# Writing out the step loop of three engines in a CIN recommender kernel

### What does this kernel compute?

```python
e = jnp.stack([tbl_f[ids[:, f]] for f in range(32)], axis=1)      # (1024, 32, 32)
x0, prev, outs = e, e, []
for W in (filter_0, filter_1):                                     # (1024, 128) and (4096, 128)
    z = jnp.einsum('bhd,bmd->bhmd', x0, prev).reshape(b, h * m, d)
    prev = jax.nn.relu(jnp.einsum('bpd,pn->bnd', z, W))
    outs.append(prev)
z = jnp.sum(jnp.concatenate(outs, axis=1), axis=-1)                # (1024, 256)
h = jnp.concatenate([z, dense_ctx], axis=1)
h = jnp.maximum(h @ W_top1 + b_top1, 0.0)                          # 272 -> 512
h = jnp.maximum(h @ W_top2 + b_top2, 0.0)                          # 512 -> 256
y = h @ W_top3
```

### What does the change do?

The three calls of `run_steps` on GpSimd, ScalarE and VectorE become plain Python loops over all 70 steps (-4 to 65), with `inner` false everywhere. Their programs then have no hardware loop, no backward branch and no register in a wait or an address; every number is a constant. What each step computes and waits for stays the same, as do TensorE's loop and SyncE's program.

```diff
@@ -308,7 +308,8 @@
-            run_steps(pool, step, 16, 16, 48)
+            for i in range(-4, BLOCKS + 2):
+                step(i, i, False)
@@ -385,7 +386,8 @@
-            run_steps(act, step, 16, 16, 48)
+            for i in range(-4, BLOCKS + 2):
+                step(i, i, False)
@@ -568,7 +570,8 @@
-            run_steps(dve, step, 16, 16, 48)
+            for i in range(-4, BLOCKS + 2):
+                step(i, i, False)
```

### What does the profiler show before the change?

How to read it: one execution, slowest core, us unless ns; L and a number is a source line. 1 busy time by engine, 2 the same in 40 slices (tenths; PEclk the granted TensorE clock), 3 DMA queues, 4 the chain that set the end, 5 groups by cost and what they waited for, 6 DMA issues and landing times.

```text
span 1745.3 us, 32809 instructions
## 1 busy us (share of the span) xinstructions
PE 1651.5 (95%) x7080; PEld 1321.4 (76%) x7080; DVE 1531.1 (88%) x4742; ACT 1365.3 (78%) x4502; POOL 1333.7 (76%) x1036
## 2 busy tenths in 40 slices
PE   0299999999999999999999999999999999999998
PEld 0268788887887788788877888888888878888863
DVE  1249999999999999999989999999999999899884
ACT  1298888888888888888868888888888888888850
POOL 7688888888887888888878888878888876666530
PEclk9999999999999999999999999999999999999999
DMA  3467666776676667767756766776677666766430
GB/s 105 138 146 162 156 139 156 159 161 133 155 161 156 132 155 163 159 133 158 163 119 157 162 136 154 160 160 133 157 162 160 134 154 154 162 130 156 85 73 0
DMA packets 131701, 248.76 MB, mean 143 GB/s; under 512 B 24129, under 2 KB 53057, under 8 KB 131426
## 3 DMA queue, kind: packets, MB, share of 16 engines
q0 software_dynamic: 45056, 138.44, 43.5%
q1 hardware_dynamic: 86498, 109.02, 19.9%
HBM read 100.57 MB, written 12.59 MB: 65 GB/s over the span
## 4 chain that ended last, share of the span: by engine, by line
PE 91%; DVE 2%; POOL 2%; issue 1%; ACT 1%; DMA 1%; SPq 0%; DVEq 0%; ACTq 0%
PE bank L591 30%; PE bank L592 29%; PE bank L593 29%; POOL rows L236 2%; DVE chain L483 1%; ACT work L349 1%; PE bank L667 1%; PE bank L611 1%; DVE run L517 1%; DVE run L543 0%; PE bank L659 0%; PE bank L657 0%; PE bank L658 0%; DMA base<-turned 0%; POOL pair_lo L248 0%
## 5 line engine op out<-in xcount | busy, mean ns | idle before, releaser
L349 ACT ACTIVATE work<-bank,x_rows 128x128 f32<-128x128 f32 x4096 | 1150.0, 389 | 250.4 <-PE bank L593 243.3
L483 DVE SCALAR_TENSOR_TENSOR chain<-bank,x_rows,chain 128x128 f32<-128x128 f32 x3072 | 850.1, 342 | 56.1 <-PE bank L593 47.4
L591 PE MATMUL bank<-w_h,cur_h 128*128 128x512 f32 x2048 | 807.9, 394 | 13.4 <-DVE chain L483 10.1
L592 PE MATMUL bank<-w_h,cur_l 128*128 128x512 f32 x2048 | 798.8, 390 | 0.0
L593 PE MATMUL bank<-w_l,cur_h 128*128 128x512 f32 x2048 | 798.5, 390 | 0.0
L591 PEld LDWEIGHTS bank<-w_h,cur_h 128*128 128x128 f32 x2048 | 384.9, 188 | 126.3 <-DVE chain L483 38.8
L593 PEld LDWEIGHTS bank<-w_l,cur_h 128*128 128x128 f32 x2048 | 385.0, 188 | 81.2
L592 PEld LDWEIGHTS bank<-w_h,cur_l 128*128 128x128 f32 x2048 | 385.3, 188 | 76.0
L262 POOL TENSOR_TENSOR scaled_sum<-work 128x512 f32<-128x512 f32 x256 | 341.1, 1332 | 72.8 <-ACT work L349 64.5
L248 POOL TENSOR_TENSOR pair_lo<-pair_z,pair_hi 128x1024 fp32r<-128x1024 f32 x128 | 328.9, 2570 | 63.6 <-ACT pair_hi L328 36.9
L483 DVE SCALAR_TENSOR_TENSOR chain<-bank,x_rows,scaled_sum 128x128 f32<-128x128 f32 x1024 | 286.1, 342 | 62.6 <-PE bank L593 58.0
(11 more groups left out here) (54 smaller groups left out, 590.0 us busy)
## 6 DMA issues: line engine op xcount, KB each, us to landing
work<-work POOLq DMA_DIRECT2D x256, 512.0 KB, 4.9
rot<-turned SPq DMA_DIRECT2D x256, 256.0 KB, 4.7
base<-turned SPq DMA_DIRECT2D x64, 256.0 KB, 4.6
turned<-columns SPq DMA_DIRECT2D x256, 32.0 KB
last_hl<-turned SPq DMA_DIRECT2D x128, 64.0 KB, 4.3
rows<-tbl,ids_now POOLq DMA_INDIRECT x256, 4.3
turned<-columns SPq DMA_DIRECT2D x256, 16.0 KB
work<-w SPq DMA_DIRECT2D x1, 2048.0 KB, 9.3
```

The lines of the kernel that those rows point to most:

```text
L349: mul = act.activation(scaled[:, d, g, N * j:N * j + N], bank[:, U_SCALED[q], N * j:N * j + N], ACT.Copy, scale=x_rows[:, r % 8, f, d:d + 1])
L483: dve.scalar_tensor_tensor(chain[:, d, j, :], bank[:, U_CHAINED[GROUPS * d + g], N * j:N * j + N], x_rows[:, slot % 8, GROUP * (GROUPS + g ...
L591: pe.matmul(acc, wh, hi, start=start, stop=False)
L592: pe.matmul(acc, wl, hi, start=False, stop=False)
```

### How fast was the old version?

| what | value |
| --- | --- |
| median of 3 runs | 1744.23 us (1743.28 to 1744.66) |
| profiled execution: its own time, its span | 1748.27 us, 1745.3 us |
| TensorE matmul busy | 1651.5 us (95%), 7080 recorded |
| VectorE, ScalarE, GpSimd busy | 1531.1 (88%), 1365.3 (78%), 1333.7 us (76%) |
| share of the chain that ended last | TensorE 91%, VectorE 2%, GpSimd 2%, "issue" 1% |
| instruction queue 14 | 136 packets, 1.11 MB |

### What did the forecast say?

TensorE was taken to bound the steps, its matmuls almost without a gap. Removing VectorE's backward branch near 884 us was to save 6.5 us (3.3 idle, about 3.2 low clock): 1744.2 - 6.5 = 1737.7 us, range 1734.5 to 1741.0 us.

### Did it help?

Change in run time: -0.28%.

The changed kernel took 1739.87 us (median of 10 runs, 1738.46 to 1741.58) against 1744.45 us for the kernel before (median of 10 runs): a ratio of 0.9972, with a 95% interval of 0.9963 to 0.9982. That is 4.6 us less. The two traces lie further apart: 1745.3 us before and 1737.0 us after, 8.3 us. The executions of one kernel spread over some 2 to 3 us, and the profiled execution of before was among its slower ones; its own time, 1748.27 us, is above all ten timed runs, while the profiled execution after took 1739.24 us. So the traces say where the time went, and the timed runs how much of it there is.

A forecast was written before the change was run, and what follows sets the result against it.

The forecast's parts named there:

- the backward jump in the middle of VectorE's loop: Near 884 us, between the loop's two turns: VectorE stands still 1.98 and 3.52 us, TensorE idles 3.29 us; 6.5 us gain.
- The price of that place: Two stretches around the loop's edge: 29 matmul records missing at 0.225 us, 6.5 us: 3.3 idle, about 3.2 low clock.
- the jump costs because of the code fetched behind it: VectorE's stops of 1.98 and 3.52 us near 884 us, read as jump to the loop's first instruction and code fetching.
- Straight code is fetched in time: Steps already written out run at the same 113 records a stretch, so written-out code was expected to bring no fetch stalls.
- The rival: Longer code fetched late, two TensorE stalls of 6.5 us in 32 newly written steps: about 1751 us; slower by over 0.2%: 0.03.
- nothing else of the change lies on the path: Outside the loop's edge, cheaper waits on registers only shorten engines that have spare time; no gain counted.

### Why was the prediction right, and where its reasoning was not?

The prediction was 1737.7 us, from 6.5 us of gain at one place, the backward jump in the middle of VectorE's loop; measured were 1739.87 us and a ratio of 0.9972, 4.6 us of gain. The direction was right and the time lies within the range given, 1734.5 to 1741.0 us. One step of the reasoning failed.

**The main cause was named: VectorE's stop at its far backward jump.** Before the change VectorE stood still for 1.98 us and again for 3.52 us around 884 us, where its loop of 16 steps starts its second turn, and TensorE was idle for 3.29 us behind it. With VectorE's program alone written out the kernel took 1736.46 us against 1746.4 us. With ScalarE's and GpSimd's written out instead it took 1751.18 us, and TensorE still waited 3.11 us. ScalarE's own stop of 2.59 us, seen with VectorE alone written out, costs at most 0.3 us of the two steps around the edge.

**The price of that place was right in the traces.** It was read as 29 missing matmul records x 0.225 us = 6.5 us, half of it idle time and half lower clock. The two steps around the edge took 55.91 us before and 49.63 us after, 6.3 us less. The low clock was no accident of one execution: 30 executions of the kernel before had a mean granted clock of 0.996 or 0.997, the ten of the changed kernel 0.998. The records of the clock have it at half speed for 6.8 us, from 889.6 us, while TensorE still stood idle, to 896.5 us. TensorE's work resumed at 890.71 us.

**That the jump costs because of the code fetched behind it is well supported.** The trace of the kernel before has VectorE's branch at 882.31 us and its next register instruction 3.22 us later; at the end of the loop, where the same branch is not taken, the next instruction comes 0.11 us later. With VectorE alone looping, each of its two stops has one packet of the instruction queue in it, and none lies beside them. A backward jump by a few instructions, put into the changed kernel at the same place, cost nothing (1739.92 us there, a ratio of 0.9966 to before, against 0.9972 for the change). Nor is a turn of a hardware loop with its register instructions enough: TensorE's loop of four steps, left as it was, jumps back thirteen times, and its next register instruction comes 0.27 to 0.29 us later, with no gap between matmuls. The Trainium skill (Runtime: NRT & Kernel Launch, section Instruction fetch mechanics) says that a taken branch whose target lies outside the two pages held has to fetch that page before the engine goes on. By that rule VectorE's long jump would stall and the short one not, and the runs agree. The packets do not name their engine, and a far jump on VectorE without register instructions was not tried.

**Straight code is fetched in time, as predicted.** No "issue" of VectorE's comes near 884 us any more, and the instruction queue moved 106 packets instead of 136. The rival, late fetches in the longer code that would have given about 1751 us, did not come. The kernel with ScalarE's and GpSimd's programs written out did take 1751.18 us, but with VectorE still looping and for another reason, given below.

**What failed is the step "nothing else of the change lies on the path", cheaper waits on registers only shortening engines with spare time.** VectorE is busy 88% of the span, but not equally through a step: for some 15 us of it, it goes from one instruction to the next without a pause. In a plain step (22) it entered that stretch 0.17 us later than in the changed kernel. The delay arises two groups earlier, behind a pause (that group began 2.14 instead of 1.96 us into the step), and is carried through to the end, where TensorE's weight load waited 0.25 us for VectorE's chain; in the changed kernel that wait is gone. VectorE's register instructions cost 0.12 us in each of 22 plain steps and 0.18 us in each of the four fold steps, 3.3 us together (24.87 to 24.75 us and 25.99 to 25.81 us). With ScalarE and GpSimd still looping the plain steps took 24.76 us, so theirs are free. The kernel before had shown this: its nine plain steps from 5 to 15, already written out, took 24.75 us each against 24.87 us in the loop. The forecast took both halves for equal because it counted about 113 matmul records in a stretch of 25.4 us, and the 0.12 us is half of one record's 0.225 us.

**And the change gave time back on GpSimd.** In every loop step two instructions begin within 0.3 us of each other: VectorE's addition into `halves`, with both inputs in SBUF, and GpSimd's subtraction into `cur_l`. In the traces one of them goes through at full speed and the other is held up. In most steps VectorE is first, and GpSimd has time to spare. In every eighth step (4, 12, ... 52) VectorE has the extra product `fifth` ahead of it and comes 0.28 us later in the changed kernel (4.64 instead of 4.36 us into the step), and the order can turn. If GpSimd is first, the addition takes 1.71 us instead of 0.68 us and the step 26.04 us. If VectorE is first, GpSimd takes 1.6 to 1.9 us instead of 1.29 us and the step 25.02 us.

In GpSimd's loop form `cur_l` starts 0.1 us later in steps 20 and 36 and 0.4 us later in 28 and 44 (the kernel with GpSimd alone in its loop, against the changed one). In the kernel before, where VectorE was late too, that let VectorE win in 28 and 44; with VectorE written out it let it win in all four. With GpSimd written out GpSimd wins in all four: 1.6 us lost against before, and 4 us against what VectorE's part alone brings. The kernel before had shown the race, too: its steps 4 and 12, already written out, took 26.1 us, and steps 28 and 44 in the loop 25.1 us. The same race made the kernel with ScalarE and GpSimd written out slower than before: VectorE, late by its own loop, lost in the four fold steps as well (26.98 instead of 25.99 us each) and in 28 and 44.

With the order made certain by one wait in the changed kernel the time was 1732.64 us, a ratio of 0.9911 to before; with VectorE's and ScalarE's programs written out and GpSimd in its loop it was 1735.8 us, 0.9931. The Trainium skill (SBUF — State Buffer, section SBUF: two separate sides) describes an exclusive lock on the port pair that VectorE and GpSimd share: whichever starts first has it for its whole instruction and the other is blocked, and a VectorE instruction with two SBUF inputs takes it against a GpSimd instruction that reads SBUF. The traces agree within 0.13 us: in either order the pair takes 1.84 us from the start of the winner to the end of the loser, where one wholly behind the other would be 0.68 + 1.29 = 1.97 us. Where the two begin within 0.03 us of each other, the profile's starts don't tell who was first: VectorE won there with the later start.

So the sum by the traces is 6.3 us at the edge, 3.3 us from VectorE's registers, less 1.6 us of lost races, 8.0 us. The forecast left out both of the last two, which partly cancel; that its 6.5 us came out near is in part luck.

**Open.** The timed medians differ by 4.6 us in one comparison and, for the changed kernel with a short backward jump added, by 6.5 us in another, against 8.3 us between the traces. Both profiled executions of the kernel before (1745.3 and 1745.0 us) are in the upper half of its spans. What makes its executions spread by 3.5 us was not looked into; the intervals of the two ratios (0.9972 and 0.9966) overlap.

### What carries over to other kernels?

Ask of each engine by itself whether writing out its loop pays: here VectorE alone was worth 9.9 us, and with the other two written out as well some 3.6 us of it were lost again by the traces (801.58 against 797.96 us for steps 16 to 47), because an engine off the path that gets faster by 0.1 to 0.4 us may take something shared from one that is on it. Where VectorE and GpSimd have SBUF work in the same stretch, look for one kind of instruction with two durations (0.68 and 1.71 us) and see which began first; one wait that fixes the order of the pair took 1.03 us off each of seven steps. An engine that is 88% busy may be the limit for a part of every step, so the cost of its register instructions has to be looked for there and not in its share of the span. And where a kernel has the same step both written out and in a loop, time both forms in the trace first: here 24.75 against 24.87 us, and 26.1 against 25.1 us, showed both effects that were missed.

### What did the runs show of the hardware?

- VectorE's far jump stopped it twice, for 1.98 us and, two instructions later, for 3.52 us; ScalarE's stop at its jump, 2.59 us of idle time, was made up but for 0.3 us. A jump of a few instructions cost nothing on VectorE, and TensorE's jumps over four steps of its own code left no gap.
- With a gap of 3.29 us on TensorE came 6.8 us at half the granted clock, begun 1.1 us before the gap ended. The edge lost 6.3 us in all, so the low clock cost about as much as the gap.
- A VectorE addition of 128x512 floats from SBUF took 0.68 us alone and 1.71 us when GpSimd's subtraction had begun 0.13 us earlier. Begun within 0.03 us of each other, it was GpSimd that lost (1.87 us instead of 1.29 us), though its record starts first: the start in the profile doesn't settle who is first. Either way the pair took 1.84 us from the winner's start to the loser's end.
- The pattern repeats exactly. The same winner came in the same steps of both traces of the kernel before (GpSimd in 20 and 36, VectorE in 28 and 44).
